# Decoding the chosen pairs of a product-key search with two-byte integers and a doubled digit

### Which function is being tuned?

```python
sim = jnp.einsum('bpnhd,pkhd->pbnhk', q, pk_keys)
...
scores, idx = jax.lax.top_k(sim, PK_TOPK)            # 16 of 128, both halves
idx0 = idx[0]
idx1 = idx[1] * NUM_KEYS
index = (idx0[..., :, None] + idx1[..., None, :]).reshape(b, n, HEADS, PK_TOPK * PK_TOPK)
score = (scores[0][..., :, None] + scores[1][..., None, :]).reshape(b, n, HEADS, PK_TOPK * PK_TOPK)
final_scores, pk_idx = jax.lax.top_k(score, FINAL_TOPK)
final_indices = jnp.take_along_axis(index, pk_idx, axis=-1)
final_scores = jax.nn.softmax(final_scores, axis=-1)
...
k = jnp.einsum('bnhk,bnhkd->bnhd', kv_scores, keys_table[ind])
v = jnp.einsum('bnhk,bnhkd->bnhd', kv_scores, values_table[ind])
```

### What does the change do?

The key numbers (`vals_f`), the digit and the row 0 to 15 (`count16`) become BF16; all are integers up to 127. The digit is written twice side by side, the comparison is laid out over pairs of columns, and the 512 results go to a BF16 tile of their own (`picked`) instead of `pair_sum`.

```diff
-        count16 = sb("count16", [P, TOP])
+        count16 = sb("count16", [P, TOP], BF16)
...
-        vals_f = sb("vals_f", [P, 4, TOP], F32, c)
+        vals_f = sb("vals_f", [P, 4, TOP], BF16, c)
...
-        digit_f = sb("digit_f", [P, 2, TOP], F32, c)
+        digit_f = sb("digit_f", [P, 2 * TOP, 2], BF16, c)
+        picked = sb("picked", [P, 2 * TOP * TOP], BF16, c)
...
-                    link(dve.tensor_copy(digit_f[:, :, :], digit[:, :, :]))
-                    link(dve.tensor_tensor(pair_sum[:, :].rearrange("p (k a) -> p k a", a=TOP),
-                                           digit_f[:, :, :].rearrange("p h k -> p (h k)").unsqueeze(2)
-                                           .to_broadcast([P, 2 * TOP, TOP]),
-                                           count16[:, :].unsqueeze(1).to_broadcast([P, 2 * TOP, TOP]), ALU.is_equal))
-                    link(dve.tensor_tensor(grid(pair_sum), grid(pair_sum),
+                    link(dve.tensor_copy(digit_f[:, :, :], digit[:, :, :].rearrange("p h k -> p (h k)").unsqueeze(2)
+                                         .to_broadcast([P, 2 * TOP, 2])))
+                    pairs = [P, 2 * TOP, TOP // 2, 2]
+                    link(dve.tensor_tensor(picked[:, :].rearrange("p (k a two) -> p k a two", a=TOP // 2, two=2),
+                                           digit_f[:, :, :].unsqueeze(2).to_broadcast(pairs),
+                                           count16[:, :].rearrange("p (a two) -> p a two", two=2).unsqueeze(1)
+                                           .to_broadcast(pairs), ALU.is_equal))
+                    link(dve.tensor_tensor(grid(picked), grid(picked),
                                            halves[:, s, :, :].unsqueeze(2).to_broadcast(shape), ALU.mult))
                     link(dve.tensor_reduce(found[:, s, :, :].rearrange("p h k -> p (h k)"),
-                                           pair_sum[:, :].rearrange("p (k a) -> p k a", a=TOP), AX.X, ALU.add))
+                                           picked[:, :].rearrange("p (k a) -> p k a", a=TOP), AX.X, ALU.add))
```

### Where does the old version spend its time?

How to read it: one execution, slowest core, us unless ns; L and a number is a source line. 1 busy time by engine, 2 the same in 40 slices (tenths; PEclk the granted TensorE clock), 3 DMA queues, 4 the chain that set the end, 5 groups by cost and what they waited for, 6 DMA issues and landing times.

```text
span 14302.0 us, 237581 instructions
## 1 busy us (share of the span) xinstructions
PE 9259.7 (65%) x66479; PEld 8096.4 (57%) x66479; DVE 9118.2 (64%) x34430; ACT 5633.5 (39%) x15166; POOL 10191.9 (71%) x10520
## 2 busy tenths in 40 slices
PE   0466650000677777777777877777777777777775
PEld 0355540000566666666666766666666666666665
DVE  9877763333666666666666666666666666666663
ACT  0133320000344444444444444445444444444442
POOL 0377777777477777777777777777777777777777
PEclk9876665555698888888888888888888888888887
DMA  5000012222133333333333333333333333333333
GB/s 208 7 6 6 7 30 20 22 23 24 47 108 109 108 108 107 108 107 108 107 108 107 108 109 107 107 107 108 108 108 107 107 107 107 109 108 108 107 107 100
DMA packets 584717, 1256.44 MB, mean 88 GB/s; under 512 B 207145, under 2 KB 309050, under 8 KB 574652
## 3 DMA queue, kind: packets, MB, share of 16 engines
q0 software_dynamic: 466976, 1089.02, 28.3%
q1 hardware_dynamic: 107132, 140.66, 2.9%
q10 hardware_dynamic: 9504, 12.98, 0.3%
HBM read 1153.16 MB, written 88.80 MB: 87 GB/s over the span
## 4 chain that ended last, share of the span: by engine, by line
DVE 34%; PE 18%; issue 13%; POOL 6%; ACT 4%; DVEq 1%; DMA 0%; POOLq 0%; ACTq 0%; PEldq 0%
POOL ring L1348 6%; PE kT_ps L1507 4%; PE v_ps L1508 4%; DVE diag L2086 4%; DVE pair_sum L2057 2%; DVE pair_sum L2061 2%; DVE found L2063 2%; DVE vals_i L2014 2%; DVE rest L2013 2%; DVE vals_i L2016 2%; PE wide L1372 1%; DVE best_i L2014 1%; PE wide L1488 1%; DVE vals L2012 1%; PE wide L1381 1%
## 5 line engine op out<-in xcount | busy, mean ns | idle before, releaser
L1348 POOL DMA_INDIRECT ring<-in_memory,index x8192 | 7892.8, 963 | 2766.5 <-issue 2390.6
L1507 PE MATMUL kT_ps<-diag,ring 128*128 128x128 f32 x16384 | 3518.9, 300 | 127.8 <-DMA ring<-in_memory,index 127.6
L1508 PE MATMUL v_ps<-ring,diag 128*128 128x128 f32 x16384 | 3500.1, 298 | 33.4 <-issue 33.0
L1507 PEld LDWEIGHTS kT_ps<-diag,ring 128*128 128x128 f32 x16384 | 2852.9, 218 | 189.5 <-DMA ring<-in_memory,index 122.2
L1508 PEld LDWEIGHTS v_ps<-ring,diag 128*128 128x128 f32 x16384 | 2815.0, 215 | 0.0
L834 POOL DMA_INDIRECT sorted_src<-moved,place x1120 | 1165.3, 1040 | 908.8 <-DVE place L746 580.9
L1709 ACT ACTIVATE diag<-ident,mem_w 128x128 f32<-128x128 f32 x4096 | 1244.7, 386 | 0.2 <-issue 0.2
L923 POOL DMA_INDIRECT rows<-node_table,index x1056 | 998.8, 946 | 342.7 <-issue 332.4
L2086 DVE TENSOR_SCALAR diag<-ident,mem_w 128x128 f32<-128x128 f32 x4096 | 881.9, 304 | 221.7 <-PE v_ps L1508 185.6
L1003 PE MATMUL ends_ps<-ident,ends 128*32 128x128 f32 x3 | 0.8, 412 | 1403.2 <-DVEq L1159 1403.2
L1772 DVE SCALAR_TENSOR_TENSOR x<-wide,w_exp,x 128x128 f32<-128x128 f32 x512 | 178.6, 349 | 1114.0 <-PE wide L1364 1113.6
(11 more groups left out here) (469 smaller groups left out, 21709.0 us busy)
## 6 DMA issues: line engine op xcount, KB each, us to landing
ring<-in_memory,index POOLq DMA_INDIRECT x8192
running<-zero_row SPq DMA_DIRECT2D x48, 1024.0 KB, 26.3
routed<-in_route_wr SPq DMA_DIRECT2D x128, 257.0 KB
sorted_src<-moved,place POOLq DMA_INDIRECT x1120, 2.2
rows<-node_table,index POOLq DMA_INDIRECT x1056, 2.9
segment_first<-zero_row SPq DMA_DIRECT2D x16, 1024.0 KB, 18.0
running<-state ACTq DMA_DIRECT2D x66, 192.0 KB, 2.4
adjT<-in_adjT SPq DMA_DIRECT2D x128, 64.0 KB
```

The lines of the kernel that those rows point to most:

```text
L1348: pool.indirect_dma_start(out=ring[:, (h % 2) * TOP + k, :], out_offset=None, in_=io["memory"], in_offset=bass.IndirectOffsetOnAxis(ap=ind ...
L1507: pe.matmul(kT_ps[:, 0:D], row[:, 0:D], d, start=(k == 0), stop=(k == TOP - 1))
L1508: last = pe.matmul(v_ps[:, 0:D], d, row[:, D:2 * D], start=(k == 0), stop=(k == TOP - 1))
```

### How long did it take before?

| what | us |
|---|---|
| time, median of 3 (lowest to highest) | 14306.55 (14304.7 to 14318.11) |
| the profiled execution: its time, its span | 14303.78, 14302.0 |
| busy: PE, DVE, ACT, POOL | 9259.7, 9118.2, 5633.5, 10191.9 |
| gathers of the memory, L1348, 8192 of them, busy | 7892.8 |
| two-byte comparison in the sort, L228, 512 elements, mean of 281 | 0.683 |

### Faster or slower?

The kernel now needs 1.0% less time.

The changed kernel takes 14175.08 us (median of 4 executions, 14160.17 to 14175.64) against 14307.38 us (14304.7 to 14318.11), a ratio of 0.9899 with a 95% interval of 0.9888 to 0.9911: 132 us less. The profiled execution took 14160.17 us, with a span of 14158.4 us.

A forecast was written before the change was run, and what follows sets the result against it. GpSimd's chain of 8192 gathers was taken as the bound, a floor of 160 us a pass, with about 255 us to be had. Waits 65, stretch 40 and a gatherless pass 4 summed to 109 us: 14198 us, range 14120 to 14275.

The forecast's parts named there:

- Comparison, product, cast and reduce: VectorE's decode: comparison and product, 693 and 692 ns before, to be shortened; cast 207 to about 235 ns; reduce stays 686 ns.
- 1x speed: The prediction's term for the old comparison and product on VectorE: 693 and 692 ns for 512 elements.
- Waits for TensorE: GpSimd idle until TensorE frees ring rows: 88 us beyond the usual gaps, of which the change should remove about 65.
- the twenty steps with search and decode: Steps where TensorE stands behind VectorE, claimed to cause GpSimd's waits; shortening them should remove most of 88 us.
- Stretched gathers: Gathers beyond 946 ns, 139 us in all; halving comparison and product's two-source SBUF reads should take back about 40 us.
- The two terms: GpSimd's waits for TensorE, about 65 us to gain, and its stretched gathers, about 40 us, summed in the forecast.
- The pass with a decode but no gathers: A loop pass in which VectorE decodes while no gathers run; the change was to gain 4 us there.
- The chance of slower: Chance given to the changed kernel being slower: 0.03, against 0.86 for faster by over 0.2% and 0.11 within 0.2%.

### Why was the prediction right, and which step was off?

The prediction was 14198 us, a gain of 109 us, in a range of 14120 to 14275; measured were 14175.1 us, 132 us less than before.

The main cause of the outcome: GpSimd issues 8192 gathers one after another, 1.25 us each, and the change shortened what came on top of that. Its gathers were stretched by 143 us, since one that began while a VectorE instruction with two SBUF sources, or an FP32 `tensor_scalar`, was running stood still until its end, and now by 68 us: the comparison and product alone held gathers for 103 us before and for 27 us after. And its waits for TensorE, behind VectorE's chain, fell from 88 to 22 us. The chain from the first to the last gather became 147.0 us shorter: 75.2 us of gathers, 71.8 us of idle time.

- *Comparison, product, cast and reduce.* Expected were a cast of 235 ns and a reduce unchanged at 686 ns; measured were 229 and 686 ns. The comparison took 439 ns and the product 425; the comparison took 425 ns too where it did not wait for a gather (412 of 512). Two-source FP32 instructions of the kernel before took 165 ns for 4 elements, 420 for 252 and 1208 for 1008 (L1790) beside the 692 for 512, so some 160 ns and 1.04 ns an element: this is what the prediction calls 1x speed. The 425 ns are the same 160 ns and 0.52 ns an element, an estimate from these lengths. With the digit written once the comparison took 694 ns, and the kernel 14239.4 us: the doubled digit alone is worth 56 to 64 us.
- *VectorE's saving, and what of it reaches the end.* VectorE was busy for 246 us less, of which 132 us reached the end, about half.
- *Waits for TensorE: 65 us of 88.* Measured 66. Why TensorE was late was only half right, so that the size came out so near is in part luck: with about as much VectorE time taken out of the kernel before and no instruction removed, the waits fell by 39 us. The prediction put it down to the twenty steps with search and decode. These do count: with 4.1 us of searching put back in each pass of the changed kernel, the waits rose to 117 us and the time to 14274.6 us. But 97 of 108 us of gaps stand at the 33rd and 34th gather of a pass, behind a stall of about 3 us that VectorE has at the head of the loop; without the stall (one empty VectorE instruction added to each decode) the kernel before takes 14234.9 us, with 5 us of waits and its decode as slow as ever.
- *Stretched gathers: a quarter to a third of 139 us, 40 us.* This is the term that was mis-sized: 75 us. It was guessed as a share, for a halving of comparison and product. No run shows a halving: their time together fell from 1385 to 864 ns, to 0.62, which in proportion would already give 53 of the 139 us if all stretch came from them. A hold lasts from the gather's start to the instruction's end, less 126 ns (124 to 131 ns from the 5% to the 95% point of 422 cases), so if the two meet at random its cost goes with the square of what exceeds 126 ns: 128 ns for an instruction of 692 ns, 36 ns for one of 425. The comparison and product held gathers for 76 us less. The 139 us were not theirs alone: some 43 us before, and 42 after, came from the sum of pairs and from the one-source FP32 `tensor_scalar` that makes the diagonals.
- *The two terms were added as if apart.* They are not. With VectorE's time put back by wider searches and the short instructions kept, 37 us of gain were left; with VectorE's time taken out of the kernel before by narrower searches and its FP32 instructions kept, 23 us; together 132. A gather that is not held only waits for the ring if TensorE is late, and a quicker VectorE moves its instructions to other points of the gathers (stretch 162 us instead of 143). The sum came out since both terms were shortened at once; that a plain sum came near was in part luck.
- *The pass with a decode but no gathers: 4 us.* No run shows this term. VectorE's saving was 3.8 us a pass (246 us over 64 passes), and the first gather began 3.6 us later, not earlier, in the profiled execution.
- *The chance of slower, 0.03.* Faster two-byte instructions did not hold gathers for as long as slow ones: the product of 425 ns held them for 23.2 us, that of 692 ns for 36.9, by the same rule.

What stays open: why the second stall at the loop's head comes and goes with the number of instructions. It is there with the loop's own number of VectorE instructions (158 to 176 us in all, six kernels) and absent with 8 more or 16 fewer in a pass (four kernels); 16 empty instructions ahead of the loop leave it. What stands ahead of it is seen: in 60 of 61 turns of each of the six kernels a packet that reads 8192 bytes of instructions ends 1.5 to 1.6 us before the stalled instruction starts, and in the other four there is no packet at that place. That the stalled instruction waits for this packet is the reading that fits all ten kernels; why the number of instructions moves the packet was not isolated.

### What carries over to other kernels?

Where GpSimd's gathers set the pace, shorten the VectorE instructions that read two tensors in SBUF first, and the longest of them first, as the cost fell much faster than their length here (103 us at 692 ns, 27 us at 425, near the 131 and 37 us of the estimate with the square). The FP32 `tensor_scalar` of 281 ns held gathers as well, with one tensor read (18.5 us); reductions and searches beside the gathers cost nothing here (none of 298 and of 121 gathers held). Read each of several small losses of a nearly saturated engine with the others in mind: taken away one at a time they turned into one another (37 and 23 us), together they gave 132. And an experiment that adds instructions to a loop changes more than their time: keep their number, and look at the idle time at the loop's head.

### What did the runs show of the hardware?

- 8 empty VectorE instructions in a pass made the kernel before 75 us faster (14309.7 to 14234.9), as they removed 2.7 us of idle time a pass at the loop's head, and with it one packet of instructions a turn (528 to 468 on its queue); 16 ahead of the loop of the changed kernel did nothing.
- A gather that starts before a two-source instruction of 693 ns is not stretched at all, one that starts 50 to 100 ns after it by 514 ns.
- A gather that starts 30 to 39 ns after a two-source instruction of 425 ns is not held; the instruction takes 491 ns instead (100 cases).
- A one-source FP32 `tensor_scalar` over 128 columns, 281 ns, held 269 gathers for 18.5 us; a reduction of 686 ns held none of 298.
- A two-byte comparison over 512 elements takes 694 ns with one source still in the innermost step and 439 ns if that source is read in pairs, 425 where no gather delays it.
